# Staggering key stores and group loads, and idle-time matrix products, at the start of a decoder megakernel

## The edit

It is in the first block alone. On SyncE's queue the two stores of a group now stand ahead of the load of the group in front of it, with a semaphore for each group's stores. TensorE, ahead of its first job, multiplies three times with rows of ones (a 128x128 weight, 512 columns moving, the form of a job's product) into the PSUM bank that the eighth job later overwrites; it waits for the ones alone.

```diff
-                k_stored, seq_loaded = sem("k_stored"), sem("seq_loaded")
+                k_stored, seq_loaded, ones_set = [sem(f"k_stored{g}") for g in range(NG)], sem("seq_loaded"), sem("ones_set")
...
-                    for g in range(NG):
+                    def store(g):
                         sp.wait_ge(proj_copied, DH * (g + 1))
                         for c in range(DH):
                             sp.dma_start(k_dram[g * NG:(g + 1) * NG, c * P:(c + 1) * P, :].rearrange("b p t -> p b t"),
-                                         k_feat[:, c, cols(g)].rearrange("p (b t) -> p b t", t=T)).then_inc(k_stored, 16)
-                        sp.wait_ge(k_stored, 16 * DH * (g + 1))
+                                         k_feat[:, c, cols(g)].rearrange("p (b t) -> p b t", t=T)).then_inc(k_stored[g], 16)
+
+                    def load(g):
+                        sp.wait_ge(k_stored[g], 16 * DH)
                         sp.dma_start(k_seq[:, g, 0:HD, :].rearrange("p d t -> p (d t)"),
                                      k_dram[g * NG:(g + 1) * NG].rearrange("b (h d) t -> (b h) (d t)", d=HD)).then_inc(seq_loaded, 16)
+
+                    store(0)
+                    for g in range(1, NG):
+                        store(g)
+                        load(g - 1)
+                    load(NG - 1)
                     sp.wait_ge(seq_loaded, 16 * NG)
...
                 @block.tensor
                 def _(pe):
+                    pe.wait_ge(ones_set, 1)
+                    keep_busy(nc, acc[:, BANKS - 1, :], k_seq[:, 0, HD, :], k_seq[:, :, HD, :], 3)
                     for j, (job, i, c) in enumerate(JOBS):
...
                 @block.vector
                 def _(dve):
                     order = Order(dve, prepared)
-                    nc.vector.memset(k_seq[:, :, HD, :], 1.0)
+                    nc.vector.memset(k_seq[:, :, HD, :], 1.0).then_inc(ones_set, 1)
```

## The computation

```python
XQ = proj_heads(q_w).reshape(Bb, NH, NM, K, HD)   # 32 heads of 8, chunks of 16
XK = proj_heads(k_w).reshape(Bb, NH, NM, K, HD)
XV = proj_heads(v_w).reshape(Bb, NH, NM, K, HD)
ttt_lr = jnp.einsum('bnkc,hdc->bhnkd', X, ttt_lr_weight) + ttt_lr_bias.reshape(1, NH, 1, 1, 1)
...
def step(carry, x):
    Z1 = xk @ W1_s + b1_s
    grad = _ln_fused_l2_bwd(Z1, xv - xk, ln_w, ln_b)
    ...
    return ((W1_new, b1_new), out)
_, ys = jax.lax.scan(step, init, xs)
```

## Baseline

| | us |
|---|---|
| median of 3 (lowest to highest) | 1353.23 (1344.95 to 1358.87) |
| profiled execution, its span | 1352.29, 1350.5 |
| row of ones written by VectorE | 0.90 to 1.38 |
| key and value weights landed, first product on TensorE | 6.71 |
| first key store issued | 14.02 |
| loads of the four groups issued | 18.26, 26.42, 33.55, 38.84 |
| last product of the first block ends | 39.26 |
| first product of the scan | 42.55 |

### One profiled run, no edit

How to read it: one execution, slowest core, us unless ns; L and a number is a source line. 1 busy time by engine, 2 the same in 40 slices (tenths; PEclk the granted TensorE clock), 3 DMA queues, 4 the chain that set the end, 5 groups by cost and what they waited for, 6 DMA issues and landing times. The chain is left out here.

```text
span 1350.5 us, 24702 instructions
## 1 busy us (share of the span) xinstructions
PE 1203.5 (89%) x9179; PEld 778.7 (58%) x9194; DVE 963.0 (71%) x2208; ACT 549.5 (41%) x1473; POOL 251.8 (19%) x327
## 2 busy tenths in 40 slices
PE   8799999899978988898989989898999999789964
PEld 3577788677743333344555457776777776334422
DVE  1699888699976777669984999873448688743325
ACT  3112111455416666564542210015777776232212
POOL 4000000122210111305421000110000000137851
PEclk9899999999999999999999989999999999889987
DMA  6111132200011232070001000007600000539567
GB/s 186 52 51 52 51 80 82 63 2 2 2 48 48 79 114 71 25 144 1 0 1 63 2 0 1 2 1 216 174 24 18 17 29 21 155 127 285 95 107 262
DMA packets 82851, 92.89 MB, mean 69 GB/s; under 512 B 25232, under 2 KB 66214, under 8 KB 82470
## 3 DMA queue, kind: packets, MB, share of 16 engines
q1 hardware_dynamic: 73820, 77.16, 19.3%
q0 software_dynamic: 6784, 10.43, 4.3%
q10 hardware_dynamic: 2128, 3.71, 0.8%
HBM read 68.91 MB, written 22.36 MB: 68 GB/s over the span
## 5 line engine op out<-in xcount | busy, mean ns | idle before, releaser
L402 DVE TENSOR_REDUCE gqa_x_slots<-gqa_scores 128x8 f32<-128x1024 f32 x64 | 78.4, 1226 | 36.2 <-PE gqa_scores L287 36.1
L1514 DVE TENSOR_REDUCE mla_neg_max<-mla_scores 128x8 f32<-128x1024 f32 x32 | 39.2, 1224 | 76.8 <-PE mla_scores L1381 51.3
L1461 ACT ACTIVATE mla_probs<-mla_scores,mla_neg_max 128x128 f32<-128x128 f32 x256 | 90.1, 388 | 0.0
L308 PE MATMUL gqa_scoresT<-gqa_x_slotsT,gqa_keys 32*128 32x512 f32 x256 | 72.9, 642 | 18.2 <-issue 14.7
L358 ACT ACTIVATE gqa_expT<-gqa_scoresT 128x1024 f32<-128x1024 f32 x64 | 65.5, 1024 | 39.8 <-PE gqa_scoresT L308 39.8
L2186 PE MATMUL ttt_z_ps<-ttt_prod,ident 128*128 128x256 f32 x288 | 71.4, 406 | 8.6 <-DVE ttt_prod L2262 8.6
L287 PE MATMUL gqa_scores<-gqa_keys_bd,xT 32*128 32x512 f32 x256 | 72.6, 664 | 4.2 <-DVE gqa_x_slots L402 2.3
L2186 PEld LDWEIGHTS ttt_z_ps<-ttt_prod,ident 128*128 128x128 f32 x288 | 55.9, 201 | 21.6 <-DVE ttt_prod L2262 14.1
L1371 PE MATMUL mla_q_ps<-xT,mla_to_keys 128*128 128x128 f32 x512 | 63.5, 278 | 1.5 <-PEq L63 1.5
L2193 PE MATMUL ttt_w_ps<-ttt_prod,ttt_neg_ident 128*128 128x144 f32 x448 | 60.0, 295 | 4.9 <-DVE ttt_prod L2295 4.9
L2193 PEld LDWEIGHTS ttt_w_ps<-ttt_prod,ttt_neg_ident 128*128 128x128 f32 x448 | 59.4, 198 | 6.0 <-DVE ttt_prod L2295 5.3
(11 more groups left out here) (455 smaller groups left out, 2843.7 us busy)
## 6 DMA issues: line engine op xcount, KB each, us to landing
moe_w_gu<-in_moe_w_gu SPq DMA_DIRECT2D x24, 384.0 KB
gqa_keys_bd<-in_gqa_keys_bd SPq DMA_DIRECT2D x16, 512.0 KB, 3.5
moe_w_dn<-in_moe_w_down SPq DMA_DIRECT2D x24, 192.0 KB
moe_sums<-moe_zeros SPq DMA_DIRECT2D x2, 2176.0 KB, 11.8
xT<-in_x_feat SPq DMA_DIRECT2D x4, 512.0 KB
ttt_k_by_head<-ttt_k_feat SPq DMA_DIRECT2D x8, 256.0 KB, 4.4
ttt_k_seq<-ttt_k_by_head SPq DMA_DIRECT2D x4, 512.0 KB, 4.7
x_tok<-in_mla_woT SPq DMA_DIRECT2D x8, 256.0 KB, 3.2
```

Of the source, the lines that this page charges most:

```text
L308: ins = nc.tensor.matmul(scoresT[:, j % 2, :], keys[b % NBUF][group, c, :], x_slotsT[group, k % 2, :], start=True, stop=True)
L402: nc.vector.tensor_reduce(x_slots[:, b % 2, :, c * NJ + 2 * half:c * NJ + 2 * half + 2, HD].rearrange("p g j -> p j g"), scores[:, of].rea ...
L1461: ins = nc.scalar.activation(probs[:, k % NB, e, i, :], scores[:, k % 2, e, i, :], ACT.Exp, bias=neg_max[:, k % 2, e, i:i + 1], accum_out= ...
```

## Timing with the edit

The edit hardly moved the run time (-0.4%).

The changed kernel takes 1344.99 us (median of 20 runs, 1340.66 to 1353.43) against 1350.43 us for the kernel before (20 runs, 1343.64 to 1358.87). The ratio is 0.996, with a 95% interval of 0.9943 to 0.9977: about 5.4 us faster (3.1 to 7.7). The profiled execution took 1343.33 us, its span 1341.5.

What follows compares the result with a forecast made beforehand. The prediction took SyncE's queue, its last load landing about 42.1 us, to bound the first block; 2.0 us for the order, 3.0 for TensorE's rate and 0.5 for first sums took 1353.2 to about 1348 us, between 1342 and 1354.

Steps and rivals of the forecast that it cites:

- The strongest way to slower: First block: stores, loads and GpSimd's fetches slow each other, last load lands at about 44 us, time 1355 us.
- 2.0 us for the order: End of first block: stores freed from the queue's waits, TensorE and ScalarE end it, scan starts at 40.55, not 42.55.
- 3.0 for the ones: TensorE's start: key products at nearly full rate, about 7 x 0.43 us less, all passed on to ScalarE's end.
- 0.5 us for faster first sums: Start of the scan: shorter TensorE pause may speed first sums, up to about 1.2 us at VectorE, 0.5 counted.

## Afterwards

### Why the prediction was right in the sum and wrong in how it is made up

**The measured cause.** The three products of ones alone bring the whole gain. With them, and the stores and loads in the old order, the scan starts at 37.56 and 37.21 us in two executions, with the whole change at 37.48; the kernel takes 1347.58 us then, 0.9951 of the kernel before (0.9924 to 0.9979); with the whole change the ratio is 0.996 (0.9943 to 0.9977). TensorE is at full rate when the weights land (its key products take 14.00 us instead of 16.96), so ScalarE ends 2.9 us sooner, the first store goes out 2.9 us sooner, and the last load lands ahead of ScalarE's end even in the old order.

**What ends the block.** I named the last load of keys (about 42.1 us) as the end of the block before the change, and ScalarE's last activation as its end after it. That held: after the change the queue waits 5.0 us at the block's end for the other engines. The last load landed at about 32.2 us (two loads issued by 29.27, then 2.9 us of waiting); I had put 33 to 36, which fits the new order alone (about 35.8). The strongest way to slower, transfers so crowded that the last load lands at 44 us, did not come about. From ScalarE's end to the scan's start I took 0.45 us, and it is 0.30.

**The rate of TensorE.** The profile lists each key product as two records. I counted 7 records at 0.85 us that would take 0.43 once products of ones fill the wait for the weights, 3.0 us less. Measured: 2.96. With a single product of ones in place of three, TensorE paused again before the weights came, the slow records were back until 11.93 us and the scan started at 40.01. In the five executions with three products, the ones ended within 0.5 us of the first key product or ran up to it; the single product ended 3.1 us ahead. What lies between was not tried. The size was that of one execution: a second one of the kernel before was slow only until 10.24 us and ended ScalarE's work at 38.89 instead of 40.11.

**The step that failed: 2.0 us for the order and 3.0 for the ones, as two parts that add.** With the order taken first, both terms are near the runs: the order alone leaves ScalarE as the end of the block, and the ones then move that end. But I credited 2.0 us to the order and never asked what the ones do without it. The chain of stores and loads begins with the first copied keys and moves with TensorE. With the ones alone the last load was issued at 32.63 instead of 38.84 us, and landed 1.4 us ahead of the block's end. The order alone brings the scan to 40.08 (time ratio 0.9977, 0.9948 to 1.0006, not told from nothing); on top of the ones it brings nothing that the start of the scan shows. With the ones in place and the first store held until 14.48 us, the queue ended the block again and the scan started at 40.47: the old order needs the early start of its chain, and has 1.4 us to spare. Of the 6.2 us by which its last load is issued sooner, 2.9 are the earlier start; the other 3.3, a chain of 21.5 us instead of 24.8 (24.25 in a second execution), stay unexplained, and without them the last load would have landed at about 39.2 us, behind ScalarE. They lie mostly in the second group's stores, whose load follows 5.75 us behind their issue instead of 7.78. Moving GpSimd's fetches behind the first store in the kernel before gave a chain of 23.8 us, holding the store with the ones 22.2.

**The pause ahead of the scan.** I counted 0.5 us for faster first sums in the scan (TensorE adds up VectorE's products by multiplying them with the identity), since TensorE's pause ahead of them would be shorter. In the profiled executions before and after, the first variance is 6.33 us sooner and the scan's start 5.07, so 1.26 us were won there, but a short pause does not ensure it. Of six executions with a pause of 1.16 us, four took 6.10 or 6.11 us from the scan's first product to its first variance, and two took 7.62 and 7.68. All four with pauses of 2.31 to 4.19 us took 7.12 to 7.63. Nor is the gain seen further on: of the ones alone, the execution with 7.68 us began cross attention at 390.3 us, the one with 6.10 at 394.1. These are the stretches of those two, 6.10 first (stretch and length in us; busy us and instructions of PE, PEld, DVE, ACT, POOL; granted clock, DMA share, GB/s):

```profile
38.00:40.00 2.00, 1.40 (x8) 0.93 (x7) 1.92 (x5) 0.00 (x0) 0.69 (x3) 1.00 0.26 67
40.00:42.00 2.00, 2.00 (x11) 1.76 (x11) 2.00 (x5) 0.00 (x0) 0.00 (x0) 1.00 0.35 11
42.00:44.00 2.00, 2.00 (x11) 1.77 (x10) 2.00 (x6) 0.65 (x2) 0.00 (x0) 1.00 0.00 0
```

```profile
38.00:40.00 2.00, 1.46 (x5) 1.18 (x6) 2.00 (x6) 0.00 (x0) 0.46 (x2) 0.87 0.35 70
40.00:42.00 2.00, 2.00 (x6) 1.58 (x5) 2.00 (x6) 0.00 (x0) 0.00 (x0) 0.50 0.26 8
42.00:44.00 2.00, 2.00 (x8) 1.69 (x8) 1.40 (x3) 0.00 (x0) 0.00 (x0) 0.77 0.00 0
```

In the second the granted clock is 0.87 over the first stretch and 0.50 (1.2 of 2.4 GHz) over the next, where 6 records of TensorE's sums are listed instead of 11. What decides it after a pause of 1.16 us was not tried.

**The time.** I forecast 1348 us, 5.5 less than the 1353.23 known then; the wider sample of the kernel before has 1350.43, and the change brings 5.4. That the difference meets the forecast so closely owes something to chance: the interval is 3.1 to 7.7 us, the start of the scan, the safe part, is 3.2 to 5.1 us sooner than in the two executions of the kernel before, and the 0.5 us for the first sums is not shown to reach the end.

### What to carry to other kernels

When two ends of a block lie close together (here 42.1 and 40.11 us), ask first whether one early engine feeds both; making that one faster may move both ends, and rearranging the second may then buy nothing. If TensorE starts its real work at half rate, try filling its wait for inputs with unneeded products that last until about when they land: three did it here, one, which ended 3.1 us ahead, gained nothing. Test the parts of a change one at a time, since a sum that comes out right may hide a part that does nothing.

### What was not expected of the hardware

The stretch at half rate at TensorE's start is not of one length: without ones, or with one, the key products came to 0.43 us at 12.78, 12.66, 11.96, 11.93 and 10.24 us in five executions, from starts between 6.54 and 6.71. The profile lists a granted clock of 1.00 there, although the records stand at twice their later distance; the distance is the safer reading. The Trainium skill, TensorE: Matmul & The Clock Gate, "Part 1: The HAM clock gate", has 1.2 GHz as the state of a cold engine and 2.4 GHz as that of a busy one. The distances agree with it: 0.85 against 0.43 us for one form of product, a factor of two.

In the old order the first group's two stores (512 KB) took 3.2 to 4.2 us over seven executions, from their issue to that of the load that waits for them. The second group's took 5.1 to 7.8 us, with a load of the same size and GpSimd's fetches under way.
